# Stores counted on a semaphore per kind, and activations of the feed-forward stage rounded on ScalarE

### What is the reference?

```python
x = x + jnp.tanh(g_xattn[0]) * _L0_xattn_ref(_layernorm(x), ctx_1024, ctx_1024, ...)   # q from x, k and v from ctx
x = x + jnp.tanh(g_ffn[0]) * _L0_ffn_ref(_layernorm(x), w1, b1, w2, b2)

def _L0_ffn_ref(x, w1, b1, w2, b2):            # 512 -> 2048 -> 512
    h = jnp.einsum('bsd,df->bsf', x, w1) + b1
    h = float2fix(h, 8)                         # round to multiples of 1/256
    h = pwlin_gelu_basic(h, 8, 8)               # piecewise-linear GELU, 33 points on [-4, 4], rounded
    h = float2fix(h, 8)
    out = jnp.einsum('bsf,fd->bsd', h, w2) + b2
    return float2fix(out, 8)
```

### Which lines change?

The one semaphore on which all stores of the projections were counted becomes three. ScalarE waits on the count of keys before it writes `kh`, on the count of queries before it writes `qh`; VectorE waits on the count of values before it writes `vt`. In the feed-forward pass the last elementwise step of a tile (add and subtract a constant, which rounds) moves from one VectorE instruction to two ScalarE instructions; the first product runs four tiles ahead (`LAG`), and the split of the next chunk's input begins two tiles earlier (`X_AT`).

```diff
-        self.stored = m.sem("stored")
+        self.k_stored = m.sem("k_stored")
+        self.v_stored = m.sem("v_stored")
+        self.q_stored = m.sem("q_stored")
...
+    def all_stored(self, engine):
+        engine.wait_ge(self.k_stored, 2 * DMA * (PNCH + 1))
+        engine.wait_ge(self.v_stored, DMA * (PNCH + 1))
+        engine.wait_ge(self.q_stored, 2 * DMA * (PNCH + KD))
...
             def chunk(i, par, more):
                 c = 2 * i + par
-                act.wait_ge(stored, 5 * DMA * c + 5 * DMA)
+                act.wait_ge(k_stored, 2 * DMA * c + 2 * DMA)
                 for n in range(KD):
                     high(c, n, kh[:, n], bqk[:, 1, n:n + 1])
...
                     c_high(i + par, 1 - par)
+                act.wait_ge(q_stored, 2 * DMA * c + 2 * DMA)
                 for n in range(KD):
                     high(c, 8 + n, qh[:, n], bqk[:, 0, n:n + 1])
...
+                dve.wait_ge(v_stored, DMA * c + DMA)
                 for t in range(TT):
                     x_low(c, t)
...
-    LAG = 3
+    LAG = 4
...
-    X_AT = 7
+    X_AT = 5
...
+            def rounded(i, s):
+                n, b = STEPS * i + s, s % 2
+                act.wait_ge(d_done, 3 * n + 3)
+                nc.scalar.activation(g1[:, b], g1[:, b], ACT.Identity, bias=round_bias[:]).then_inc(r_done, 1)
+                act.wait_ge(r_done, n + 1)
+                act.wait_ge(used, n + 1)
+                nc.scalar.activation(y[:, s % 4], g1[:, b], ACT.Identity, bias=lower_bias[:]).then_inc(y_lo_done, 1)
...
                     if exists(i, s + 1):
                         values(i, s + 1)
-                    if not narrow:
+                    if narrow:
+                        rounded(i, s)
+                    else:
                         high(i, s)
...
-            def rounded(i, s, narrow):
+            def rounded(i, s):
                 n, b = STEPS * i + s, s % 2
-                dve.wait_ge(d_done, chain(narrow) * n + 3)
-                if narrow:
-                    dve.wait_ge(used, n + 1)
-                    nc.vector.tensor_scalar(y[:, s % 4], g1[:, b], MAGIC, MAGIC, ALU.add, ALU.subtract).then_inc(y_lo_done, 1)
-                else:
-                    nc.vector.tensor_scalar(g1[:, b], g1[:, b], MAGIC, MAGIC, ALU.add, ALU.subtract).then_inc(d_done, 1)
+                dve.wait_ge(d_done, 4 * n + 3)
+                nc.vector.tensor_scalar(g1[:, b], g1[:, b], MAGIC, MAGIC, ALU.add, ALU.subtract).then_inc(d_done, 1)
...
-                if exists(i, s + 1):
-                    rounded(i, s + 1, narrow)
+                if exists(i, s + 1) and not narrow:
+                    rounded(i, s + 1)
```

More of the change, by code:

```diff
@@ L212 @@
 PBANKS = 4
-STORES = DMA * (5 * PNCH + 3 + 2 * KD)
 MAX_AFTER = {PNCH - 3: (2, 2, 2, 2, 1, 1, 1, 1, 0, 1, 0, 1),
@@ L283, in project_pass @@
         pj_free = lead.pj_free
-        stored = lead.stored
+        k_stored, v_stored, q_stored = lead.k_stored, lead.v_stored, lead.q_stored
         x_v = x.rearrange("(c t p) d -> c p t d", p=P, t=TT)
@@ L306, in _ @@
             load(1, 1)
-            sp.sem_inc(stored, 5 * DMA)
+            sp.sem_inc(k_stored, 2 * DMA)
+            sp.sem_inc(v_stored, DMA)
+            sp.sem_inc(q_stored, 2 * DMA)
             def store_k(c):
                 sp.wait_ge(pj_free, TILES * c + 4 + BANKS)
-                sp.dma_start(feat(k_hi)[c], words(kh[:])).then_inc(stored, DMA)
-                sp.dma_start(feat(k_lo)[c], words(kl[:])).then_inc(stored, DMA)
+                sp.dma_start(feat(k_hi)[c], words(kh[:])).then_inc(k_stored, DMA)
+                sp.dma_start(feat(k_lo)[c], words(kl[:])).then_inc(k_stored, DMA)
             def chunk(c, par, more):
@@ L320, in chunk @@
                 sp.wait_ge(pj_free, TILES * c + 8 + BANKS)
-                sp.dma_start(v_v[c], vt[:]).then_inc(stored, DMA)
+                sp.dma_start(v_v[c], vt[:]).then_inc(v_stored, DMA)
                 sp.wait_ge(pj_free, TILES * c + 12 + BANKS)
-                sp.dma_start(feat(q_hi)[c], words(qh[:])).then_inc(stored, DMA)
-                sp.dma_start(feat(q_lo)[c], words(ql[:])).then_inc(stored, DMA)
+                sp.dma_start(feat(q_hi)[c], words(qh[:])).then_inc(q_stored, DMA)
+                sp.dma_start(feat(q_lo)[c], words(ql[:])).then_inc(q_stored, DMA)
             with sp.Fori(0, NCH // 2 - 2) as i:
@@ L328, in _ @@
                     chunk(2 * i + par, par, True)
-            sp.wait_ge(stored, 5 * DMA * (SEQ // CH + 1))
+            sp.wait_ge(k_stored, 2 * DMA * (SEQ // CH + 1))
+            sp.wait_ge(v_stored, DMA * (SEQ // CH + 1))
+            sp.wait_ge(q_stored, 2 * DMA * (SEQ // CH + 1))
             lead.load_qk(sp, 0, 0)
@@ L343, in store_rest @@
             sp.wait_ge(pj_free, TILES * c + 8 + BANKS)
-            sp.dma_start(v_v[c], vt[:]).then_inc(stored, DMA)
+            sp.dma_start(v_v[c], vt[:]).then_inc(v_stored, DMA)
             for mt in range(KD):
                 sp.wait_ge(pj_free, TILES * c + 9 + mt + BANKS)
-                sp.dma_start(feat(q_hi)[c, :, mt], words(qh[:, mt])).then_inc(stored, DMA)
-                sp.dma_start(feat(q_lo)[c, :, mt], words(ql[:, mt])).then_inc(stored, DMA)
-            sp.wait_ge(stored, STORES)
+                sp.dma_start(feat(q_hi)[c, :, mt], words(qh[:, mt])).then_inc(q_stored, DMA)
+                sp.dma_start(feat(q_lo)[c, :, mt], words(ql[:, mt])).then_inc(q_stored, DMA)
+            lead.all_stored(sp)
         @block.gpsimd
@@ L666, in _ @@
                 if q == 2:
-                    pool.wait_ge(stored, STORES)
+                    lead.all_stored(pool)
                 if q in (2, 3, 4):
@@ L1189, in feed_pass @@
         upper_bias = m.sb("upper_bias", [P, 1])
+        round_bias = m.sb("round_bias", [P, 1])
         x_raw = m.sb("x_raw", [P, KD, CH])
@@ L1226, in feed_pass @@
         d_done = m.sem("d_done")
+        r_done = m.sem("r_done")
         y_hi_done = m.sem("y_hi_done")
@@ L1297, in _ @@
             nc.scalar.activation(gate_t[:], gate[:], ACT.Tanh).then_inc(gate_done, 1)
-            act.wait_ge(gate_done, 3)
+            act.wait_ge(gate_done, 4)
             def values(i, s):
@@ L1345, in _ @@
             nc.gpsimd.memset(upper_bias[:], CELL - MAGIC).then_inc(gate_done, 1)
+            nc.gpsimd.memset(round_bias[:], MAGIC).then_inc(gate_done, 1)
             with pool.Fori(0, TILES // 2) as i:
@@ L1360, in _ @@
             dve.wait_ge(small_in, 3 * DMA)
-            dve.wait_ge(gate_done, 3)
+            dve.wait_ge(gate_done, 4)
             def on_grid(i, s):
```

### What does the profiler show before the change?

How to read it: one execution, slowest core, us unless ns; L and a number is a source line. 1 busy time by engine, 2 the same in 40 slices (tenths; PEclk the granted TensorE clock), 3 DMA queues, 4 the chain that set the end, 5 groups by cost and what they waited for, 6 DMA issues and landing times. The chain is left out here.

```text
span 2109.6 us, 31809 instructions
## 1 busy us (share of the span) xinstructions
PE 1998.9 (95%) x10594; PEld 1256.9 (60%) x10594; DVE 1666.4 (79%) x2723; ACT 884.6 (42%) x1142; POOL 969.9 (46%) x404
## 2 busy tenths in 40 slices
PE   7998999999999999999999999686999999999997
PEld 6887774444444444444444444465778778778775
DVE  6454656777867877678777774687899999999998
ACT  3222224555545555455555556354323323223322
POOL 1000005666656666566666667586333333333332
PEclk9999999999999999999999999898999999999999
DMA  6749349033213333123333000797101101101110
GB/s 244 259 160 288 123 150 228 16 81 76 52 42 76 81 81 76 28 64 78 81 81 76 11 12 16 257 341 256 38 1 61 60 2 58 60 18 42 60 40 22
DMA packets 117728, 200.29 MB, mean 95 GB/s; under 512 B 7632, under 2 KB 41424, under 8 KB 117584
## 3 DMA queue, kind: packets, MB, share of 16 engines
q1 hardware_dynamic: 117584, 198.48, 32.7%
HBM read 122.43 MB, written 75.50 MB: 94 GB/s over the span
## 5 line engine op out<-in xcount | busy, mean ns | idle before, releaser
L193 DVE TENSOR_REDUCE att_mx<-att_sm 128x1 f32<-128x512 f32 x1024 | 670.3, 675 | 204.9 <-PE att_sm L182 204.7
L649 POOL TENSOR_TENSOR att_psum<-att_probs 128x2048 f32<-128x2048 f32 x127 | 582.0, 4582 | 404.6 <-PE att_den L800 349.8
L685 ACT ACTIVATE att_probs<-att_st 128x1024 f32<-128x1024 f32 x512 | 496.8, 1021 | 426.6 <-PE att_st L759 364.0
L182 PE MATMUL att_sm<-att_ks,att_qs 96*128 96x512 f32 x1024 | 454.0, 450 | 17.8 <-DVE att_mx L193 17.5
L182 PEld LDWEIGHTS att_sm<-att_ks,att_qs 96*128 96x128 f32 x1024 | 190.4, 188 | 356.3 <-DVE att_mx L193 236.2
L1351 POOL TENSOR_TENSOR ffn_a<-ffn_a,ffn_v 128x512 f32<-128x512 f32 x128 | 214.2, 1673 | 408.9 <-DVE ffn_v L1372 408.9
L759 PE MATMUL att_st<-att_qs,att_ks 98*128 98x512 f32 x1024 | 324.2, 399 | 6.9 <-issue 4.9
L775 PE MATMUL att_o<-att_probs,att_vg 128*32 128x512 f32 x2048 | 275.8, 611 | 0.1
L1305 ACT ACTIVATE ffn_g<-ffn_v,ffn_lower_bias 128x512 f32<-128x512 f32 x128 | 92.8, 725 | 425.8 <-DVE ffn_v L1372 425.8
L759 PEld LDWEIGHTS att_st<-att_qs,att_ks 98*128 98x128 f32 x1024 | 194.6, 191 | 44.9 <-issue 11.1
L1525 PE MATMUL ffn_acc<-wf_hi,ffn_y 128*128 128x512 f32 x512 | 206.2, 403 | 11.2 <-DVE ffn_x_raw L1413 8.8
(11 more groups left out here) (133 smaller groups left out, 2566.2 us busy)
## 6 DMA issues: line engine op xcount, KB each, us to landing
att_qs<-q_hi SPq DMA_DIRECT2D x64, 256.0 KB, 9.2
att_ks<-k_hi SPq DMA_DIRECT2D x32, 512.0 KB, 9.3
prj_ct<-in_ctxT SPq DMA_DIRECT2D x8, 1024.0 KB, 9.5
prj_xt<-in_x SPq DMA_DIRECT2D x8, 1024.0 KB, 11.6
k_hi<-prj_kh SPq DMA_DIRECT2D x8, 1024.0 KB, 4.4
k_lo<-prj_kl SPq DMA_DIRECT2D x8, 1024.0 KB, 6.6
v<-prj_vt SPq DMA_DIRECT2D x8, 1024.0 KB, 4.4
att_qs<-q_lo SPq DMA_DIRECT2D x32, 256.0 KB, 8.0
```

The costliest lines, as they stand in the source:

```text
L182: nc.tensor.matmul(self.sm_ps[n % 2][:], self.qs[g][0:STACK, half, j, st * P:(st + 1) * P], self.ks[g][0:STACK, j, th * NT:(th + 1) * NT], ...
L193: nc.vector.tensor_reduce(self.mx2[h % 2][:, i // SB, i % SB:i % SB + 1], self.sm_ps[n % 2][:], AX_X, ALU.max).then_inc(self.sm_read, 1)
L649: nc.gpsimd.tensor_tensor(psum[q % 2][:], probs[:, slot], probs[:, slot + 1], ALU.add).then_inc(sum_done, 1)
L685: nc.scalar.activation(probs[:, s % PS, 2 * p:2 * p + 2], st_ps[p][:], ACT.Exp, scale=SCALE).then_inc(exp_done, 1)
```

### How long did it take before?

| | us |
|---|---|
| median of 3 runs (lowest, highest) | 2108.68 (2107.67, 2112.15) |
| the profiled execution: its own time | 2111.4 |
| the profiled execution: its span | 2109.6 |
| TensorE busy (share of the span) | 1998.9 (95%) |
| VectorE busy | 1666.4 (79%) |
| GpSimd busy | 969.9 (46%) |
| ScalarE busy | 884.6 (42%) |

### What did the forecast say?

VectorE and TensorE were taken as nearly level in the feed-forward pass, TensorE the limit after the change; 2108.7 less 17 us (feed-forward) and 12 us (projections) gave 2079.7, about 2080 us, range 2071 to 2093.

### What happened to the run time?

Change in run time: -1.7%.

| | us |
|---|---|
| median of 4 runs after (lowest, highest) | 2076.42 (2073.28, 2077.55) |
| median of 4 runs before, same chip | 2110.41 |
| ratio after / before | 0.9832, 95% interval 0.982 to 0.9845 |
| the profiled execution after: its span | 2073.7 |

The kernel is faster by 34.0 us, and the spans of the two profiled executions differ by 35.9 us. Five marks on TensorE say where they differ: the start of the last group of keys of the projections (`prj_pj<-prj_w_hi,prj_c_hi`), the first and the last score matmul of attention (`att_st`), and the first and the last matmul of the feed-forward pass.

What follows compares the result with a forecast made beforehand.

Steps and rivals of the forecast that it cites:

- TensorE would become the limit and 17 of 20 lost us would come back: Feed-forward pass: with the rounding off VectorE, TensorE limits throughout at 4.63 us a tile; 17 of 20 us return.
- The other 3 us: Feed-forward pass: rest of the 20 us, going to late accumulator takes and ScalarE waiting for the next chunk's input.
- VectorE's tile was put at 3.8 us: Feed-forward pass: without the rounding, VectorE, still waiting for ScalarE's two table functions, needs about 3.8 us a tile.
- The rounding was taken as 1.40 us of VectorE's time: Feed-forward pass: the rounding costs VectorE 1.40 us of each tile.
- The longer lead: Feed-forward pass: no separate gain given; the next chunk's input, split two tiles earlier, may make ScalarE wait.
- 12 us were forecast: Projections: keys' stores, long before free, end ScalarE's wait for the query's store; 12 us gained.
- the lowered clock behind those waits: Projections, last chunks: granted clock of 0.50 behind the long TensorE wait, worth 2 to 3 us.
- Attention starts that much earlier: Attention, behind the projections: it starts earlier by the projections' gain, 12 us.
- The strongest way to a slower kernel: Feed-forward pass: in-order ScalarE holds the rounding, second product waits 0.3 us more a tile; about 2118 us; slower 0.04.

### Why was the prediction right in its sum, and too low for the projections?

**The outcome.** The change makes the kernel 34.0 us faster (2110.4 to 2076.4 us), and it is two gains, which add up. Counting the stores of keys, values and queries apart gives 18.8 us by itself (14 to 22 us by its interval), because ScalarE no longer holds back the writing of keys until the last chunk's queries are stored; moving the rounding off VectorE gives 15.2 us by itself (12 to 19 us), because TensorE no longer waits for VectorE at the end of each chunk of the feed-forward pass. Most of what the rounding took of VectorE was time in which GpSimd held it up: with GpSimd's subtraction cut to 32 of 512 columns it takes 0.43 us in place of 1.40. 2080 us was forecast, with a range of 2071 to 2093.

**Feed-forward: TensorE would become the limit and 17 of 20 lost us would come back.** Right in the amount and in the limit. TensorE's first to last matmul of the pass went from 616.9 to 599.6 us, 17.3 us less. The other 3 us were to go to the takes of the accumulators and to ScalarE waiting for the next chunk's input; that missed, as behind its first matmul of the pass TensorE waits for neither, 0.0 us. What is left lies in the spacing of the matmuls: 200 / 859 = 0.2328 us in place of the 50.0 / 216 = 0.2315 us that the forecast assumed, which over 2560 matmuls is some 3 us. VectorE's tile was put at 3.8 us without the rounding, from its chain behind ScalarE's two table functions. The timeline of the kernel after, VectorE late in the pass, shows 2024.32 - 2020.41 = 3.91 us from tile to tile, with a wait of 0.81 us for ScalarE in it, under TensorE's 4.7:

```profile
2020.41 0.90 DVE L1406 TENSOR_TENSOR ffn_g<-ffn_g 128x512 f32<-128x512 f32 x1 [0.81 <-ACT ffn_g L1319]
2021.23 0.74 DVE L1390 TENSOR_SCALAR ffn_a<-ffn_h,ffn_b_t 128x512 f32<-128x512 f32 x1
2021.89 0.68 DVE L1412 SCALAR_TENSOR_TENSOR ffn_g<-ffn_a,ffn_g 128x512 f32<-128x512 f32 x1
2022.49 0.42 DVE L1396 TENSOR_SCALAR ffn_v<-ffn_a 128x512 int32<-128x512 int32 x1
2022.83 0.68 DVE L1418 TENSOR_TENSOR ffn_g<-ffn_g 128x512 f32<-128x512 f32 x1
2024.32 0.90 DVE L1406 TENSOR_TENSOR ffn_g<-ffn_g 128x512 f32<-128x512 f32 x1 [0.81 <-ACT ffn_g L1319]
```

**The rounding was taken as 1.40 us of VectorE's time.** As an amount to be saved that was right, as a cost of the instruction it was not. With GpSimd's subtraction cut to 32 of 512 columns, the other columns left out and the rounding kept on VectorE, the rounding took 0.43 us and the kernel 21.0 us less. About 0.97 us of each 1.40 was a hold by GpSimd. The Trainium skill's page "SBUF — State Buffer", section "Who interferes with whom", says that VectorE and GpSimd share one pair of ports; that a VectorE instruction in a two-port mode contends for it, whichever issues first keeping the pair for its whole instruction; and that a VectorE instruction with two SBUF inputs contends with a GpSimd instruction that reads SBUF. The traces agree on who is held: the rounding, begun after GpSimd's subtraction, took 1398 against 427 ns, and the split of the input, with two SBUF inputs, is held as well (below). That the ports are what holds them is the page's account; no trace shows a port, nor in which mode the rounding ran.

**The longer lead** was counted into the sum only as part of the whole, and the chance that ScalarE's wait for the next chunk's input would bite was named. Alone, the lead of four tiles changed nothing (ratio 0.9998), and without it the rounding on ScalarE still left TensorE only 1.2 us of waits inside the pass. With both, the pass took 599.6 us against 601.6; that is at most 2 us, one profiled execution each.

**Projections: 12 us were forecast; 18.8 us were gained. This is the step that missed.** The mechanism was right: with the stores alone, the wait for the query's store and TensorE's long waits behind it vanish. The mis-sized term is the lowered clock behind those waits, and the two together were booked at less than their own sum (12.3 + 2 to 3 us, of which 12 were kept). Compare the moments at which SyncE issues a chunk's store of keys: the kernel after was 1.0 us ahead at chunk 4, 11.1 at chunk 5, 18.1 at chunk 6 and 20.0 at chunk 7. So the first held chunk cost 10.0 us, the second 7.0 and the third 1.9, together 18.9, where TensorE's idle time was 6.3, 4.4 and 1.6, together 12.3. (In the other three kernels with the single store semaphore the same three steps cost 16.9, 18.0 and 18.6 us, one profiled execution each.) The other 6.6 us are nearly all matmuls at half pace. In the first step, from 190 to 209 us the kernel before issued 44 matmuls and the kernel with the stores alone 92, and 48 matmuls at 19 / 92 us each are 9.9 us, of which TensorE stood still for 6.3. The busy time by stretch of the kernel before shows them at both places, by the granted clock and the count of matmuls:

```profile
190.00:200.00 10.00, 6.64 (x29) 5.09 (x28) 0.75 (x1) 0.69 (x1) 0.00 (x0) 0.96 1.05 400
200.00:204.00 4.00, 1.07 (x2) 0.77 (x3) 2.48 (x4) 1.26 (x2) 0.00 (x0) 0.50 1.05 400
...
240.00:250.00 10.00, 5.62 (x23) 4.13 (x22) 2.91 (x5) 1.26 (x2) 0.00 (x0) 0.85 0.56 210
250.00:255.00 5.00, 5.00 (x15) 3.91 (x15) 1.38 (x3) 0.15 (x1) 0.00 (x0) 0.61 0.00 0
255.00:260.00 5.00, 5.00 (x26) 4.09 (x25) 3.15 (x5) 1.83 (x3) 0.00 (x0) 1.00 0.00 0
```

After 6.3 us of standing still the clock was at 0.50, the lower of the two levels (1.2 of 2.4 GHz), from 200 to 209 us; after 4.4 us it was at 0.61 on average from 250 to 255 us. The forecast counted one such drop, over five microseconds. The Trainium skill's page "TensorE: Matmul & The Clock Gate", section "What's actually happening", says that activity releases the lower level; the trace agrees, as behind the second wait matmuls ran at the lower level first, and from 255 us on the granted clock was back at 1.00.

**"Attention starts that much earlier"** held at its start, 20.0 us earlier; at its last score matmul 18.1 us were left. Attention's own length was 989.0 us before and 990.9 after. Whether the 2 us are a loss to the change stays open: the four kernels with the single store semaphore took 988.7 to 991.1 us, the longer ones being those that began attention some 2 us sooner.

**The strongest way to a slower kernel,** 2118 us by ScalarE holding the rounded tiles back, did not come. ScalarE is busy 60% of the pass and TensorE waits for its tiles for 0.0 us.

### What carries over to other kernels?

Ask of a semaphore that counts several kinds of transfer which of them the waiting instruction really needs: here keys waited for queries they had nothing to do with. ScalarE waited so in seven chunks, up to 9.4 us each, and TensorE stood still only in the last three, which also hold score tiles of attention. Price a wait of TensorE by the later arrival of the next landmark, not by its idle time; 12.3 us idle cost 18.9. And before an instruction's mean time is taken as its cost, look in the timeline for what runs beside it: 0.43 us of rounding appeared as 1.40 because GpSimd had started first.

### What did the runs show of the hardware that was not expected?

The hold by GpSimd did not disappear with the rounding, it moved to whatever VectorE does next. In the kernel after, the split of the next chunk's input (`ffn_x_lo`, two SBUF inputs) went from 680 to 1615 ns, and the residual (`ffn_x`) from 741 to 972 ns:

```profile
L1450 DVE TENSOR_TENSOR ffn_x_lo<-ffn_x_raw,ffn_x_hi 128x512 fp32r<-128x512 f32 x32 | 51.4, 1615 | 3.7 <-ACT ffn_x_hi L1338 3.7
L1444 DVE SCALAR_TENSOR_TENSOR ffn_x<-ffn_x_raw,ffn_gate_t,ffn_x 128x512 f32<-128x512 f32 x32 | 29.8, 972 | 0.0
```

With GpSimd's subtraction cut to 32 columns they were 685 and 745 ns. In the kernel after TensorE does not wait for them.

The hold goes both ways. GpSimd's subtraction took 1673 ns on average for 512 columns and 631 ns for 32, but these are not its own times. In the first tile, where VectorE has nothing to do beside it, it took 1.29 us for 512 columns (kernel before) and 0.26 us for 32. In the tiles behind it VectorE's addition with two SBUF inputs has started just before it. With 32 columns, the first tile, then VectorE and GpSimd in a later one:

```profile
1486.99 0.26 POOL L1351 TENSOR_TENSOR ffn_a<-ffn_a,ffn_v 128x32 f32<-128x32 f32 x1 [17.97 <-DVE ffn_v L1372]
...
1703.90 0.68 DVE L1394 TENSOR_TENSOR ffn_g<-ffn_g 128x512 f32<-128x512 f32 x1
...
1704.06 0.64 POOL L1351 TENSOR_TENSOR ffn_a<-ffn_a,ffn_v 128x32 f32<-128x32 f32 x1 [3.99 <-DVE ffn_v L1372]
```

The addition ends at 1704.58 us and the small subtraction at 1704.70 us, just behind it. So some 0.38 us of each subtraction (0.64 - 0.26, and 1.67 - 1.29 for 512 columns) is time in which VectorE holds GpSimd, and only then does GpSimd hold VectorE's rounding.

Matmuls of the same form are issued a little further apart in the kernel after than with the small subtraction: 859 against 866 in the 200 us behind 1800 us, 0.233 against 0.231 us, both with TensorE busy throughout and the granted clock at 1.00. Over 2560 matmuls that is some 5 us, and it is about what the small subtraction gained beyond the rounding on ScalarE alone (21.0 against 15.2 us); that kernel also had 859. Between 1500 and 1600 us, where TensorE waits in none of them, the kernel before had 433, the kernel after 432 and the small subtraction 436, so the wider spacing is not simply the price of rounding on ScalarE. The small subtraction changes the activations, too. What sets the pace apart was not tried and stays open.
